# Attention units with their products cut into pieces and the value products gathered in the middle

## The edit

Every projection is cut into four pieces of three matmuls, placed between the half steps of `scores_exp` and the pairs of `scores_max`; a unit has at most two projections ("a", "b") and two small jobs ("as", "bs"). `probs_v` of the last two key tiles of the unit before, its `sums`, and `probs_v` of the first two key tiles of this unit now stand together in the middle of the unit. `maxima` comes before the end of the second projection. The high part of the maxima goes to ScalarE, `at_lo` to GpSimd with two buffers for `at_f`; the value bias is folded into `bo_row` once at the start, the mask `keep` becomes bf16, and the router's products take two token tiles at a time.

```diff
-            [[("v", 1)], [], [], [("v", 2)], [("v", 3)]],
-            [[("k", 3)], [], [], [("o", 0)], [("o", 1)]],
...
+            {"a": ("v", 2), "b": ("v", 3)},
+            {"a": ("k", 3), "b": ("q", 3)},
+            {"a": ("o", 0), "b": ("o", 1), "bs": ("lt", 0)},
+            {"a": ("o", 2), "b": ("o", 3), "as": ("lt", 1), "bs": ("lt", 2)},
+            {"a": ("k", 0), "b": ("q", 0), "as": ("lt", 3), "bs": ("rt", 0)},
+            {"a": ("k", 1), "b": ("q", 1), "as": ("rt", 1), "bs": ("rs", 0)},
+            {"a": ("k", 2), "b": ("q", 2), "as": ("rt", 2), "bs": ("rt", 3)},
+            {"a": ("v", 0), "b": ("v", 1), "as": ("rs", 1)},
...
# TensorE, one unit
                         scores_max(unit + 1, nu, 0)
-                    if has_prev:
-                        probs_v(unit - 1, ..., 2, prev_bank)
-                    fill(0)
-                    scores_exp(unit, u, 0)
+                    scores_exp(unit, u, 0, 0)
+                    fill("a", 0)
+                    scores_exp(unit, u, 0, 1)
+                    fill("a", 1)
                     if has_next:
                         scores_max(unit + 1, nu, 1)
-                    if has_prev:
-                        probs_v(unit - 1, ..., 3, prev_bank)
-                    fill(1)
-                    scores_exp(unit, u, 1)
+                    fill_small("as")
+                    scores_exp(unit, u, 1, 0)
+                    fill("a", 2)
                     if has_next:
                         scores_max(unit + 1, nu, 2)
+                    scores_exp(unit, u, 1, 1)
+                    fill("a", 3)
                     if has_prev:
-                        sums(unit - 1, prev_bank)
-                    probs_v(unit, u, b, 0, bank)
-                    scores_exp(unit, u, 2)
+                        probs_v(unit - 1, ..., 2)
+                        probs_v(unit - 1, ..., 3)
+                        sums(unit - 1, (u - 1) % UNITS)
+                    for kt in range(2):
+                        probs_v(unit, u, b, kt)
+                    scores_exp(unit, u, 2, 0)
+                    fill("b", 0)
                     if has_next:
                         scores_max(unit + 1, nu, 3)
-                    probs_v(unit, u, b, 1, bank)
-                    fill(2)
-                    scores_exp(unit, u, 3)
+                    scores_exp(unit, u, 2, 1)
+                    fill("b", 1)
+                    fill("b", 2)
                     if has_next:
                         maxima(unit + 1)
-                    fill(3)
-                    fill(4)
+                    fill_small("bs")
+                    scores_exp(unit, u, 3, 0)
+                    fill("b", 3)
+                    scores_exp(unit, u, 3, 1)
# VectorE, one unit
+                        maximum(unit + 1, 0)
+                        read(b, kind, t, ps_job[1], ...)      # "b" of the unit before, if q or o
                         maximum(unit + 1, 1)
-                    fill(1)
+                    fill("as", "lt", "rs")
                         maximum(unit + 1, 2)
-                        output_lo(unit - 2, (u - 2) % UNITS)
+                    fill("a", "k", "o")
+                        normalise(unit - 1, (u - 1) % UNITS)
                         maximum(unit + 1, 3)
-                    fill(2)
-                        split_maxima(unit + 1)
-                        normalise(unit - 1, (u + 1) % 2)
-                    fill(3)
-                    late()
-                        maximum(unit + 2, 0)
-                    fill(4)
+                        maxima_lo(unit + 1)
+                    fill("bs", "lt", "rs")
...
# ScalarE: new between the exponents of key tiles 2 and 3
+                        maxima_hi(unit + 1)
# GpSimd
+                nc.gpsimd.tensor_tensor(out=at_lo[:, g, q], in0=at_f[:, u % 2, :], in1=at_hi[:, g, q].bitcast(F32), op=ALU.subtract).then_inc(at_lo_done, 1)
# last sum of a unit: from its end to the start of the next
+                        add_up(unit - 1, 2)
```

More of the change, by code:

```diff
@@ L179, in attention @@
         JOBS = [
[8 rows of a table removed]
-        ]
[8 rows of a table added]
+        ]
+        ENDS = ("as", "a", "bs", "b")
+        BEGINS = ("a", "as", "b", "bs")
+        BANK = {"a": 0, "as": 1, "b": 1, "bs": 0}
+        OUTPUTS = [[-2], [-1], [], [0], [1, 2], [3], [4], [5]]
         WEIGHT_ORDER = "kqvo"
         OF_BATCH_BEFORE = ("o", "rt", "rs")
-        OF_BATCH_AFTER = [("lt", t) for t in range(KT)] + [(kind, t) for t in range(3) for kind in "kq"] + [("v", 0)]
+        OF_BATCH_AFTER = [("lt", t) for t in range(KT)] + [(kind, t) for t in range(3) for kind in "kq"] + [("v", 0), ("v", 1)]
         PROLOGUE = OF_BATCH_AFTER
-        READ_BESIDE = [range(0, 2), range(2, 6), range(6, 8), range(8, len(PROLOGUE))]
-        EPILOGUE = [("o", t) for t in range(KT)] + [(k, t) for t in range(KT) for k in ("rt", "rs")]
-        PER_BATCH = sum(len(place) for slot in JOBS for place in slot)
+        READ_BESIDE = [range(0, 2), range(2, 6), range(6, 8), range(8, len(PROLOGUE) - 1)]
+        EPILOGUE = [("o", t) for t in range(KT)] + [("rt", 0), ("rt", 1), ("rs", 0), ("rt", 2), ("rt", 3), ("rs", 1)]
+        PER_BATCH = sum(len(unit) for unit in JOBS)
         JOBS_END = PER_BATCH * B - len(EPILOGUE)
-        assert len(EPILOGUE) % 2 == 0 and PER_BATCH % 2 == 0
+        assert len(PROLOGUE) % 2 == 0
         def jobs_of(first, last):
             n, table = 0, []
[L204 to L215, removed]
+            for unit in JOBS:
+                row = {}
+                for place in ENDS:
+                    if place not in unit:
+                        continue
+                    kind, t = unit[place]
+                    if (first and kind in OF_BATCH_BEFORE) or (last and (kind, t) in OF_BATCH_AFTER):
+                        continue
+                    row[place] = (kind, t, n)
+                    n += 1
+                table.append(row)
             return table
@@ L233, in read_out, with freed_by @@
                 "rt": lambda: (xnT_done, KT * (b - 1) + t + 1),
-                "rs": lambda: (rscore_done, KT * (b - 1) + t + 1),
+                "rs": lambda: (rscore_done, RS * (b - 1) + t + 1),
                 "lt": lambda: (xT_lo_done, KT * (b + 1) + t + 1),
             }[kind]()
-        def jobs_done(b, first, last, kind, t):
[L240 to L244, removed]
+        def freed_by(b, table, u, place):
+            before = None
+            for i in range(u + 1):
+                for p in BEGINS:
+                    if (i, p) == (u, place):
+                        if before is None:
+                            return read_out(b - 1, "v", BANK[place])
+                        return read_out(b, *before)
+                    if p in table[i] and BANK[p] == BANK[place]:
+                        before = table[i][p][:2]
+            raise KeyError(place)
+        def jobs_done(b, first, last, kind, t):
+            for row in jobs_of(first, last):
+                for k, a, n in row.values():
+                    if (k, a) == (kind, t):
+                        return job_base(b) + n + 1
             raise KeyError(kind)
@@ L360, in body @@
             def body(b, first, last):
-                table = jobs_of(first, last)
                 for u in range(UNITS):
[L363 to L370, removed]
+                    unit = UNITS * b + u
@@ new lines, in body @@
+                    if u == 2:
+                        if not last:
+                            for t in range(2, CT):
+                                sp.wait_ge(ctx_lo_done, CT * (b + 1) + t - 1)
+                                load_ctx(b + 1, t)
+                        spill_q(NG * b + 3, 3)
+                        spill_k(NG * b + 3, 3)
+                    if u == 3:
+                        if not last:
+                            load_keep(b + 1)
+                        if not first:
+                            store_x2(b - 1, 0)
+                            store_x2(b - 1, 1)
@@ new lines, in body @@
+                    if u == 4 and not first:
+                        store_x2(b - 1, 2)
+                        store_x2(b - 1, 3)
+                    if u == 6:
+                        if not last:
+                            stack_row(b + 1, 0)
+                        if not first:
+                            store_xn(b - 1)
+                    if u in (5, 6, 7) and not last:
+                        spill_q(NG * (b + 1) + u - 5, u - 5)
+                        spill_k(NG * (b + 1) + u - 5, u - 5)
@@ L378, in body @@
+                    if u == 6 and not first:
+                        store_router(b - 1, 0)
                     if u == 7:
@@ L383, in body @@
                         load_residual(b)
[L384 to L395, removed]
-                    if not (last and u == UNITS - 1):
[L397 to L414, removed]
+                        if not first:
+                            store_router(b - 1, 1)
```

(238 more changed lines are left out.)

171 lines of the change are left out of this document (62 added, 109 removed), and 6 rows, old and new, of the table JOBS.

## What the kernel has to compute

```python
x = x + attention(layernorm(x), ctx, ctx, mask)       # wq, wk, wv, wo with biases
# inside: scores = q k^T / sqrt(32), masked; attn = softmax(scores); out = (attn v) wo^T + bo
xn = layernorm(x)
scores = (xn @ Wg.T).T                                # router: 8 experts
top_vals, token_idx = top_k(scores, capacity)
x = x + scatter_add(silu(xg W1^T) * (xg W3^T) @ W2^T * softmax(top_vals))
```

## Where the time went without the edit

| | before |
|---|---|
| time, median of 3 runs | 3411.69 us (3408.19 to 3412.36) |
| profiled execution, span | 3401.7 us |
| TensorE busy (matmul) | 3012.1 us, 89% |
| VectorE, ScalarE, GpSimd busy | 2214.9, 1109.4, 1410.5 us |
| 300 to 2100 us: TensorE busy | 1618.5 us of 1800 |
| 300 to 2100 us: units | 111, 16.2 us each |
| granted TensorE clock there | 0.98 to 0.99 of 2.4 GHz |
| store of 256 KB (`out<-tok`), issue to landing | 2.0 us median |

### Profiler output for the unedited kernel

The page is one execution under the profiler, slowest core; times in us unless marked ns, Lnnn a source line. Parts: engine busy times, 40 slices in busy tenths (PEclk is TensorE's granted clock), DMA queues, the critical chain, the costliest instruction groups (busy, mean ns, idle before and its releaser), DMA issues. The chain is left out here.

```text
span 3401.7 us, 52049 instructions
## 1 busy us (share of the span) xinstructions
PE 3012.1 (89%) x17977; PEld 2154.7 (63%) x17977; DVE 2214.9 (65%) x2708; ACT 1109.4 (33%) x1911; POOL 1410.5 (41%) x786
## 2 busy tenths in 40 slices
PE   6889889889899899898898898329999999999998
PEld 4455555555555565555565564217888888878887
DVE  4877877877877878878878777673435345344431
ACT  2433434434334333333334333101322223213221
POOL 2665665565665665655656655301111211121111
PEclk8999999999999999999999998659999999999999
DMA  5444444344354344444444432211323323223221
GB/s 174 103 116 138 123 121 138 110 133 133 103 141 132 109 135 125 122 129 119 116 133 133 116 104 79 106 37 38 98 52 79 94 50 99 76 60 98 49 65 22
DMA packets 147804, 349.19 MB, mean 103 GB/s; under 512 B 16497, under 2 KB 18033, under 8 KB 141489
## 3 DMA queue, kind: packets, MB, share of 16 engines
q1 hardware_dynamic: 133296, 312.98, 31.4%
q0 software_dynamic: 14336, 33.56, 5.3%
HBM read 227.33 MB, written 117.70 MB: 101 GB/s over the span
## 5 line engine op out<-in xcount | busy, mean ns | idle before, releaser
L792 DVE TENSOR_REDUCE mx<-ps_max 128x2 f32<-128x1024 f32 x512 | 624.6, 1220 | 228.1 <-PE ps_max L505 225.4
L681 ACT ACTIVATE probs<-ps_exp 128x512 f32<-128x512 f32 x1024 | 554.9, 595 | 489.8 <-PE ps_exp L519 488.3
L949 POOL TENSOR_TENSOR psumk<-probs 128x1024 f32<-128x1024 f32 x128 | 304.5, 2379 | 808.1 <-PE ps_av L551 780.9
L949 POOL TENSOR_TENSOR psumk<-psumk,probs 128x1024 f32<-128x1024 f32 x256 | 613.6, 2397 | 21.4 <-ACT probs L681 4.1
L1636 POOL DMA_INDIRECT out<-y,idx_out x64 | 102.8, 1606 | 920.1 <-DVE y L1532 673.6
L505 PE MATMUL ps_max<-ks,qs 98*128 98x512 f32 x1024 | 352.1, 426 | 89.4 <-DVE mx L792 72.3
L1390 PE MATMUL ps_h<-exT_hi,ew_hi 128*128 128x512 f32 x1024 | 401.8, 392 | 1.5 <-DVE exT_lo L1508 1.5
L519 PE MATMUL ps_exp<-qs,ks 100*128 100x256 f32 x2048 | 388.0, 311 | 14.4 <-ACT probs L681 10.0
L519 PEld LDWEIGHTS ps_exp<-qs,ks 100*128 100x128 f32 x2048 | 293.6, 194 | 167.8 <-issue 83.3
L1390 PE MATMUL ps_h<-exT_lo,ew_hi 128*128 128x512 f32 x1024 | 399.2, 390 | 0.0
L1390 PE MATMUL ps_h<-exT_hi,ew_lo 128*128 128x512 f32 x1024 | 398.9, 390 | 0.0
(11 more groups left out here) (195 smaller groups left out, 5058.7 us busy)
## 6 DMA issues: line engine op xcount, KB each, us to landing
qs<-q_parts SPq DMA_DIRECT2D x192, 256.0 KB, 5.1
ks<-k_parts SPq DMA_DIRECT2D x192, 256.0 KB, 7.0
w_stage<-in_weights SPq DMA_DIRECT2D x48, 1024.0 KB, 4.8
tok<-in_x SPq DMA_DIRECT2D x32, 1024.0 KB, 6.2
k_parts<-k_st SPq DMA_DIRECT2D x64, 512.0 KB, 2.9
q_parts<-q_st SPq DMA_DIRECT2D x64, 512.0 KB, 2.8
ctx_f<-in_ctx SPq DMA_DIRECT2D x64, 256.0 KB, 6.0
out<-tok SPq DMA_DIRECT2D x64, 256.0 KB, 2.0
```

What stands on the lines that cost most here:

```text
L681: nc.scalar.activation(probs[:, kt, h, :], ps_exp[:, h, :], ACT.Exp, scale=SCALE).then_inc(exp_done, 1)
L792: nc.vector.tensor_reduce(out=mx[:, :, pair], in_=ps_max[:, :, :], axis=AX_X, op=ALU.max).then_inc(max_done, 1)
L949: nc.gpsimd.tensor_tensor(out=psumk[:, :, :], in0=probs[:, 0] if step == 0 else psumk[:, :, :], in1=probs[:, step + 1], op=ALU.add).then_i ...
```

## On the chip

The edit cost 1.4% of the run time.

| | before | after |
|---|---|---|
| time, median | 3410.09 us (4 runs) | 3457.64 us (4 runs, 3447.92 to 3474.09) |
| ratio after to before | | 1.0145, 95% interval 1.0113 to 1.0177 |
| profiled execution, span | 3401.7 us | 3472.3 us |
| TensorE, VectorE, GpSimd busy | 3012.1, 2214.9, 1410.5 us | 2977.3, 1909.9, 1489.2 us |
| units in 300 to 2100 us | 111 (16.2 us each) | 107 (16.8 us each) |

The kernel became 1.45% slower, although VectorE lost 305 us of work. The profiled execution after is the slowest of its four, so its 70.6 us over the span before overstate the 47.5 us between the medians. These are TensorE's waits after, from 300 to 2100 us (total, times, longest); the first and the last answer to the two lines of the earlier trace rows, and the second, before the row copies of the maxima, is new.

A forecast was written before the change was run, and what follows sets the result against it. TensorE was taken to set the pace; -1.1 - 0.9 + 1.1 = -0.9 us a unit, with another 0.1 us for paired router products, gave about 130 us over 128 units, so 3280 us, range 3190 to 3375 us.

The forecast's parts named there:

- Waits for the row maxima: TensorE's waits for VectorE before the maxima's transposes and between maximum scores: 1.4 us a unit, 0.3 kept, 1.1 us gained.
- One stretch of 32-column products instead of four: In each unit on TensorE, fewer changes of matmul shape, at 0.3 us each, save 0.9 us a unit.
- The shorter way from the maxima to the next exponents: From the maxima's transposes to the next exponents: about 3.6 us, TensorE having 2.4 us of work, 1.1 us lost a unit.
- router products made in pairs: Router products on TensorE, made in pairs, save another 0.1 us a unit.
- The strongest way to the other side: Row copies landing 2 us later, sharing a queue, cost 3.1 us a unit, about 3530 us; slower overall given 0.14.

## Afterwards

### Why the prediction was wrong

The forecast was 3280 us, 130 us faster; the kernel took 3457.64 us, 1.45% slower than before. **The main cause is a wait that the sum did not have: VectorE's read of a key projection waits until the previous keys have been stored to DRAM, and the change moved that store, in unit 6 of each sequence, behind some 3 MB of other transfers.** VectorE stood there for up to 9.6 us, 140.6 us in all from 300 to 2100 us, and TensorE up to 8.4 us before the maxima. With the keys' low part and store alone moved one unit earlier, and all else of the change kept, the kernel took 3321.84 us, 0.9756 of the time before. Without that wait the time lies inside the range that was given, 3190 to 3375 us; it is 83 us below the 3404.84 us of the kernel before timed beside it, where 130 us had been forecast.

How the change made the wait: before, GpSimd made the low part of the keys in the unit of their projection, and the store was issued right behind that unit's row copies (in the trace of before 3.2 us ahead of the next stack loads), landing in 2.8 us by the median. The change put both into the next unit, behind the stack loads, the 1 MB store of the normed rows (which it moved from unit 4 to unit 6) and the store of the queries, while the next keys are read between the third and the fourth maximum. `k_st` is a single buffer, so VectorE stops, and with it the fourth maximum, its transposes and TensorE. With the 1 MB store alone issued later the kernel took 3419.54 us, and TensorE's longest wait fell from 8.4 to 5.9 us.

Part of the loss is the clock behind the wait. After a gap of 8.03 us the granted clock was 0.50 for 3.9 us, TensorE's lower level of 1.2 GHz, and the products started 0.43 us apart instead of 0.23 us; on the average from 300 to 1200 us the clock was 0.92 against 0.99 before. The Trainium skill tells of this in "TensorE: Matmul & The Clock Gate", section "What's actually happening": the clock depends on how busy TensorE has been. The fall to 0.50 behind the gap agrees. The sum priced each wait by its length alone. Shorter waits can bear this price too: of the twelve waits of 1.98 us before a transpose of the normed rows from 300 to 2000 us, eight were followed by a clock of 0.52 to 0.75 over the next 3 us and four by 1.00. With the keys stored early the clock was 0.96, so not all of it came back.

Point by point:

- *Waits for the row maxima, 1.4 us a unit, go but for 0.3 us.* Right of the waits meant: between the maximum scores 11.0 us are left of 58.9 us. Before the transposes the short waits went, and the long one came, 117.1 us where 94.6 us stood before. With the keys stored early the two together are 11.6 us in 110 units, 0.1 us a unit.
- *One stretch of 32-column products instead of four saves 0.9 us a unit.* Right, though somewhat too large: with the keys early, spreading the products again cost 98.7 us, 0.77 us a unit.
- *The shorter way from the maxima to the next exponents costs 1.1 us a unit, the way being 3.6 us.* Right in size: the one way read from the trace is 3.87 us, and with the keys early the row copies cost 110.4 us in 110 units, 1.0 us each on average, in 73 waits of up to 1.8 us. The parts as the prediction lists them (1.4 us, two issues of 0.6 us, a landing of 1.5 to 2 us) add up to 4.1 to 4.6 us and not to 3.6; the trace has 1.35 us up to the first issue and 2.52 us from there to the exponents, so the landing has to be counted from the start of the second issue.
- *0.1 us a unit from router products made in pairs.* Not tried alone.
- *The strongest way to the other side: row copies that land late, as they share a queue with stacks and spills.* The queue was the right place to look, the transfer was not: the row copies were waited for at most 1.8 us at a time; the store of the keys was the one that stood behind the others.

The step that failed is thus the list of what can hold VectorE. The prediction counted its reads of finished products as work of fixed length (it kept 0.3 us a unit for one), put the waits of such a read for a transfer at nothing without a reason, and did not ask where the change puts that transfer; the runs showed 140.6 us of such waits and 135.8 us in the time. What the sum also lacked is smaller: 25.7 us before a transpose that waits for VectorE's norm, where 5.3 us stood before, and 35.2 us at the loop's jump back where 8.7 us stood before. Halving the jumps, with the keys early, changed nothing in the time (3322.3 us), since TensorE then waited longer for the maxima and their row copies. With the keys early but the products spread the kernel took 3420.54 us, 0.4% more than before. So, apart from the stretch, the reordering brought nothing on balance; that it exchanged waits for maxima against waits for the copies of the maxima fits the waits above and was not tried alone.

### What to carry to other kernels

When work is moved in one engine's order, follow the single-buffered tiles: for each read that overwrites one, find the transfer that must have left it, and count the bytes that the new order puts ahead of it in the queue. A wait of an engine that is not the bottleneck is free only until the bottleneck's own input stands behind it in that engine's order. And look for waits that come once in many units, by the longest as well as by the total: one wait of about 8 us in each sequence outweighed what its eight units had gained.

### What the runs showed of the hardware

- Each of the 13 gaps of 7.6 to 8.4 us in TensorE's work from 300 to 2000 us was followed by a granted clock of 0.50 to 0.52 over the next 3 us; of the twelve gaps of 1.98 us eight were followed by 0.52 to 0.75 and four by 1.00. The clock is part of the price of a wait.
- Three more passages from full-width to 32-column products and back in a unit cost 0.26 us each (98.7 us for 128 units). The waits that the profile names for TensorE did not grow with it (147.1 us against 173.2 us from 300 to 2000 us); its busy time, whose ends are modelled, did, by 114.1 us.
- TensorE's idle time at the loop's jump back was 0.7 us on average in the kernel before (8.7 us in 13 places) and 2.7 us after the change (35.2 us in 13). With the keys early it stood in 11 places, and in 6 when a turn of the loop held two sequences. That less work stands behind the last wait of the turn after the change is a likely reason for its growth; it was argued from the order, not shown.
